# Router logits and counts move to the decay stream's PSUM bank; the early expert tiles get a third bank

**Profiler page.** One profiled execution on the slowest core, in us unless ns is written; L12 is line 12 of the kernel. 1 busy time (PEld: TensorE's weight loads), 2 busy tenths in 40 slices (PEclk: granted clock), 3 DMA queues, 4 the chain that ended last, 5 costly groups with the idle time before them and its releaser, 6 DMA issues.

```text
span 917.6 us, 17820 instructions
## 1 busy us (share of the span) xinstructions
PE 702.3 (77%) x5348; PEld 453.6 (49%) x5349; DVE 589.1 (64%) x1148; ACT 472.0 (51%) x791; POOL 498.2 (54%) x426
## 2 busy tenths in 40 slices
PE   3143668785876768676785778799999999999992
PEld 1011123231322324123241556688888888888882
DVE  5998789878697886978879273665543333333330
ACT  3243346645546554565634827367755555555550
POOL 3377678855978879688796406342222333222222
PEclk9995569686877868778777898989999999999997
DMA  6999801201121121211201223355533333332222
GB/s 209 279 269 272 216 12 33 60 12 47 41 68 50 36 68 56 64 43 34 65 24 43 66 70 79 86 149 141 152 61 48 48 49 52 48 51 47 47 23 23
DMA packets 63984, 74.30 MB, mean 81 GB/s; under 512 B 5895, under 2 KB 57646, under 8 KB 63664
## 3 DMA queue, kind: packets, MB, share of 16 engines
q1 hardware_dynamic: 51632, 57.90, 22.8%
q0 software_dynamic: 12288, 15.58, 10.2%
HBM read 31.44 MB, written 43.52 MB: 82 GB/s over the span
## 4 chain that ended last, share of the span: by engine, by line
PE 59%; DVE 21%; ACT 8%; issue 8%; DMA 1%; SPq 1%; POOL 0%; POOLq 0%; ACTq 0%; DVEq 0%
PE bank L1792 6%; PE ybank L1711 6%; PE bank L1794 6%; PE bank L1793 6%; DVE weights L1224 5%; PE pre L1724 4%; PE pre L1817 3%; PE pre L1818 3%; PE pre L1816 3%; PE ybank L1816 3%; PE ybank L1817 3%; PE ybank L1818 3%; PE bank L1653 2%; ACT arena L866 2%; PE bank L1692 2%
## 5 line engine op out<-in xcount | busy, mean ns | idle before, releaser
L764 POOL DMA_INDIRECT out<-arena x64 | 102.8, 1606 | 227.5 <-DVE arena L1523 205.7
L742 POOL TENSOR_TENSOR weights<-weights,arena 128x512 f32<-128x512 f32 x128 | 181.9, 1422 | 44.3 <-DVE weights L1230 28.7
L1792 PE MATMUL bank<-arena,weights 128*128 128x256 f16 x512 | 142.4, 278 | 15.4 <-issue 7.3
L937 ACT ACTIVATE arena<-bank 128x512 f32<-128x512 f32 x128 | 76.4, 597 | 133.5 <-PE bank L1794 129.2
L1504 DVE SCALAR_TENSOR_TENSOR arena<-arena 128x512 f16<-128x512 f32 x128 | 87.5, 691 | 85.7 <-ACT arena L941 85.5
L1793 PE MATMUL bank<-arena,weights 128*128 128x256 f16 x512 | 141.9, 277 | 0.0
L1794 PE MATMUL bank<-arena,weights 128*128 128x256 f16 x512 | 141.5, 276 | 0.0
L866 ACT ACTIVATE arena<-bank 128x504 f32<-128x504 f32 x100 | 59.3, 593 | 106.4 <-PE bank L1653 103.5
L1224 DVE TENSOR_TENSOR_SCAN weights<-arena,bank 128x512 f32<-128x512 f32 x58 | 70.2, 1210 | 57.2 <-issue 32.5
L1653 PE MATMUL bank<-arena 64*128 64x256 f16 x256 | 59.9, 322 | 54.6 <-ACT arena L866 15.7
L718 POOL TENSOR_TENSOR weights<-weights,arena 128x504 f32<-128x504 f32 x55 | 71.7, 1304 | 53.1 <-DVE weights L1224 51.3
(11 more groups left out here) (284 smaller groups left out, 1595.9 us busy)
## 6 DMA issues: line engine op xcount, KB each, us to landing
dispatch_rows<-weights SPq DMA_DIRECT2D x18, 1192.5 KB, 18.2
arena<-in_w SPq DMA_DIRECT2D x64, 256.0 KB, 4.0
arena<-dispatch_rows SPq DMA_DIRECT2D x33, 265.0 KB, 2.9
out<-rows SPq DMA_DIRECT2D x8, 512.0 KB, 3.2
weights<-in_a_log SPq DMA_DIRECT2D x1, 2048.0 KB, 11.2
weights<-level_scratch SPq DMA_DIRECT2D x1, 1024.0 KB, 5.9
out<-arena POOLq DMA_INDIRECT x64, 3.8
weights<-in_w_inT SPq DMA_DIRECT2D x2, 256.0 KB, 3.1
```

The source lines that it names most:

```text
L742: g.tensor_tensor(pair, pair, c_sb[c % 2].unsqueeze(1).to_broadcast([P, 2, PAIRS]), ALU.mult).then_inc(odd_p, 1)
L764: g.indirect_dma_start(out=out, out_offset=bass.IndirectOffsetOnAxis(tok_i[s][:, k:k + 1], 0), in_=y_sb[s][:, k, :], in_offset=None, compu ...
L1792: mm(o, wh, x_T[s][:, 0, c, :], start=(c == 0), stop=False)
```

**Timings so far.**

| | before |
|---|---|
| time, median of 3 runs | 920.02 us (919.93 to 921.04) |
| time of the profiled execution | 919.34 us |
| its span in the profile | 917.6 us |
| granted TensorE clock, mean | 0.861 |
| TensorE busy | 702.3 us (77%) |
| VectorE busy | 589.1 us (64%) |
| ScalarE busy | 472.0 us (51%) |
| GpSimd busy | 498.2 us (54%) |

**Computes.**

```
# the scan of the block
h = dA * h + dB * x_t              # per token, channel and state
y = sum(h * c_t, over the states)

# the mixture of experts
logits = x_flat @ router_w.T                      # [N, 8]
top_v, top_i = top_k(softmax(logits), 2)
for k in range(2):
    onehot = one_hot(top_i[:, k], 8)
    pos = cumsum(onehot, axis=0)[token, expert] - 1
    keep = pos < C
    slot = where(keep, expert * C + pos, E * C)
    expert_in = rows of x_flat put in their slots
    h = gelu(expert_in @ w1[expert])              # first product
    y = h @ w2[expert]                            # second product
    out += y[slot] * gate * keep
```

**Patch.** The logits and the counts become items of the decay stream: TensorE writes them to `abank` after the decay argument of step 40 and of step 45 (counted from the chunk's first), and ScalarE, not VectorE, copies them to SBUF after the exponential of that step, in its own program order. The input stream alternates between its two banks with nothing in between. The semaphores `logit_taken` and `cnt_taken` go. As no item but the inputs uses `bank[3]` any more, the first product of the tiles up to 7 goes through the banks 1, 2 and 3 in turn, and waits for the activation of three half-activations before instead of two.

```
--- before.py
+++ after.py
@@ -355,20 +355,14 @@
         e_le, e_le2 = [early_row(E_TILES * FIRST_LATE).rearrange("p (i e) -> p i e", e=FIRST_LATE) for _ in range(2)]
         e_ex, e_bel, e_local, e_row, e_row2 = [early_row(E_TILES) for _ in range(5)]
 
-        def item_bank(kind, n, k):
-            return bbank[b_bank[b_at[kind, n, k]]]
-
         def h_bank(i, b):
-            return bank[1 + b % 2] if isinstance(i, int) and i < E_TILES else bank[b]
+            return bank[1 + (4 * i + b) % 3] if isinstance(i, int) and i < E_TILES else bank[b]
 
         def y_bank(i, s):
             return ybank if isinstance(i, int) and i < E_TILES else yb[s]
 
-        def logit_bank(cp):
-            return item_bank("L", cp, 0)[:, 0:TILES * NE].rearrange("p (j e) -> p j e", e=NE)
-
-        def count_bank(cp):
-            return item_bank("N", cp, 0)[:, 0:2 * P].rearrange("p (k f) -> p k f", k=2)[:, :, 0:TILES * 2 * NE]
+        logit_bank = abank[:, 0:TILES * NE].rearrange("p (j e) -> p j e", e=NE)
+        count_bank = abank[:, 0:2 * P].rearrange("p (k f) -> p k f", k=2)[:, :, 0:TILES * 2 * NE]
 
         yb = [ybank, pre[:, 0:CHUNK], pre[:, CHUNK:2 * CHUNK]]
 
@@ -393,10 +387,9 @@
         even_v, even_p, odd_p = sem("even_v"), sem("even_p"), sem("odd_p")
         pre_ready, hb_ready, var1, std1, t1_ready, h_ready = [
             sem(k) for k in ("pre_ready", "hb_ready", "var1", "std1", "t1_ready", "h_ready")]
-        var2, std2, nrm2, x2_ready, hi_ready, logit_taken = [
-            sem(k) for k in ("var2", "std2", "nrm2", "x2_ready", "hi_ready", "logit_taken")]
-        hot_ready, cnt_taken, route_done, h_stored = [
-            sem(k) for k in ("hot_ready", "cnt_taken", "route_done", "h_stored")]
+        var2, std2, nrm2, x2_ready, hi_ready = [
+            sem(k) for k in ("var2", "std2", "nrm2", "x2_ready", "hi_ready")]
+        hot_ready, route_done, h_stored = [sem(k) for k in ("hot_ready", "route_done", "h_stored")]
         scattered = [sem(f"scattered{k}") for k in range(2)]
         w_loaded = [sem(f"w_loaded{k}") for k in range(4)]
         w_hi, w_lo = sem("w_hi"), sem("w_lo")
@@ -412,28 +405,16 @@
         NG = NCHUNK * PG
         T_SUM = 4
         L_STEP, N_STEP = 39, 43
-        AFTER_A = (("C", 0, 0), ("Z", 9, 0), ("Z", 15, 1), ("T", 37, 0), ("T", 38, 1))
-        AFTER_B = (("L", L_STEP, 0), ("N", N_STEP, 0))
+        AFTER_A = (("C", 0, 0), ("Z", 9, 0), ("Z", 15, 1), ("T", 37, 0), ("T", 38, 1), ("L", L_STEP + 1, 0),
+                   ("N", N_STEP + 2, 0))
 
         def after_decay(n):
 
             return [(kind, (n - at) // PG, k) for kind, at, k in AFTER_A
                     if (n - at) % PG == 0 and 0 <= (n - at) // PG < NCHUNK]
 
-        def after_input(n):
-
-            return [(kind, (n - at) // PG, k) for kind, at, k in AFTER_B
-                    if (n - at) % PG == 0 and 0 <= (n - at) // PG < NCHUNK]
-
         A_ORDER = [item for n in range(STEPS) for item in ([("A", n, 0)] if n < NG else []) + after_decay(n)]
-        B_ORDER = [("B", 0, 0)] + [item for n in range(STEPS)
-                                   for item in ([("B", n + 1, 0)] if n + 1 < NG else []) + after_input(n)]
         a_at = {item: k for k, item in enumerate(A_ORDER)}
-        b_at = {item: k for k, item in enumerate(B_ORDER)}
-        b_bank = [k % 2 if k <= b_at["B", NG - 1, 0] else 0 for k in range(len(B_ORDER))]
-
-        def same_bank_before(at):
-            return next((B_ORDER[k] for k in range(at - 1, -1, -1) if b_bank[k] == b_bank[at]), None)
 
 
         VEC_EVEN = [4, 9, 14]
@@ -578,7 +559,7 @@
                     sp_.wait_ge(scattered[k], 16 * 2 * TILES * ((E_CHUNK + 2 - k) // 2))
                 sp_.wait_ge(tiles_early, 1)
                 sp_.wait_ge(a_ready, a_at["A", NG - 1, 0] + 1)
-                sp_.wait_ge(b_ready, b_at["B", NG - 1, 0] + 1)
+                sp_.wait_ge(b_ready, NG)
                 for i in range(FR):
                     load_x(i, i, True)
 
@@ -890,8 +871,18 @@
             def copy_turned(cp, k):
                 act.wait_ge(a_ready, a_at["T", cp, k] + 1)
                 if cp:
-                    act.wait_ge(b_ready, b_at["L", cp - 1, 0] + 1)
+                    act.wait_ge(a_ready, a_at["L", cp - 1, 0] + 1)
                 A(x2T[k], abank[:, :].rearrange("p (j c t) -> p j c t", j=2, c=2), ACT.Copy).then_inc(a_copied, 1)
+
+            def copy_logits(cp):
+                act.wait_ge(a_ready, a_at["L", cp, 0] + 1)
+                wait(act, hot_ready, cp)
+                A(lg[:, :, :], logit_bank, ACT.Copy).then_inc(a_copied, 1)
+
+            def copy_counts(cp):
+                act.wait_ge(a_ready, a_at["N", cp, 0] + 1)
+                wait(act, route_done, cp)
+                A(counts[:, :, :], count_bank, ACT.Copy).then_inc(a_copied, 1)
 
             def weight_hi(t):
                 act.wait_ge(w_loaded[t % 4], 16 * (t // 4 + 1))
@@ -981,8 +972,12 @@
                                 copy_c(cp)
                             elif kind == "Z":
                                 copy_z(cp, k)
+                            elif kind == "T":
+                                copy_turned(cp, k)
+                            elif kind == "L":
+                                copy_logits(cp)
                             else:
-                                copy_turned(cp, k)
+                                copy_counts(cp)
                     elif main:
                         copy_ca(c, q // 2)
                     if main:
@@ -1216,12 +1211,12 @@
             def scan(c, g):
                 n_ = PG * c + g
                 dve.wait_ge(a_copied, a_at["A", n_, 0] + 1)
-                dve.wait_ge(b_ready, b_at["B", n_, 0] + 1)
+                dve.wait_ge(b_ready, n_ + 1)
 
                 before = last_user(n_, RING0, RING)
                 if before is not None:
                     dve.wait_ge(sum_done, before // 2 + 1)
-                v.tensor_tensor_scan(odd_part(n_), aslot(n_), item_bank("B", n_, 0)[:, :], 0.0, ALU.mult, ALU.add).then_inc(scan_done, 1)
+                v.tensor_tensor_scan(odd_part(n_), aslot(n_), bbank[n_ % 2][:, :], 0.0, ALU.mult, ALU.add).then_inc(scan_done, 1)
 
             def mul_even(c, g):
                 n_ = PG * c + g
@@ -1329,11 +1324,8 @@
 
             def choose(cp, i):
                 if i == 0:
-                    dve.wait_ge(b_ready, b_at["L", cp, 0] + 1)
-                    v.tensor_copy(lg[:, :, :], logit_bank(cp)).then_inc(logit_taken, 1)
+                    dve.wait_ge(a_copied, a_at["L", cp, 0] + 1)
                     return
-                if i == 1:
-                    dve.wait_ge(logit_taken, cp + 1)
                 after()
                 if i < 4:
                     first_max(lg[:, :, :], 0, i - 1)
@@ -1362,11 +1354,8 @@
             def place(cp, i):
                 flat = "p j k e -> p j (k e)"
                 if i == 0:
-                    dve.wait_ge(b_ready, b_at["N", cp, 0] + 1)
-                    v.tensor_copy(counts[:, :, :], count_bank(cp)).then_inc(cnt_taken, 1)
+                    dve.wait_ge(a_copied, a_at["N", cp, 0] + 1)
                     return
-                if i == 1:
-                    dve.wait_ge(cnt_taken, cp + 1)
                 after()
                 if i < 5:
                     done(v.tensor_tensor(seen[:, i, :], counts[:, 1, (i - 1) * 2 * NE:i * 2 * NE], seen[:, i - 1, :],
@@ -1668,27 +1657,15 @@
                 wait(pe, a_copied, a_at["Z", c, half])
                 mm(abank[:, :], small_cols(SZ + half * P, P), split_marks[:, :, pairs_of(c)], start=True, stop=True).then_inc(a_ready, 1)
 
-            def bank_free(kind, n, k):
-
-                before = same_bank_before(b_at[kind, n, k])
-                if before is not None:
-                    kind, n, k = before
-                    if kind == "B":
-                        pe.wait_ge(scan_done, n + 1)
-                    elif kind == "L":
-                        pe.wait_ge(logit_taken, n + 1)
-                    else:
-                        pe.wait_ge(cnt_taken, n + 1)
-
             def expand_b(c, g):
                 n_ = PG * c + g
                 if c == 0 and g % QG == 0:
                     pe.wait_ge(b_table_ready, g // QG + 1)
 
-                bank_free("B", n_, 0)
+                wait(pe, scan_done, n_ - 1)
                 for j in range(2):
                     cols = slice((2 * g + j) * P, (2 * g + j + 1) * P)
-                    o = item_bank("B", n_, 0)[:, j * PAIRS:(j + 1) * PAIRS]
+                    o = bbank[n_ % 2][:, j * PAIRS:(j + 1) * PAIRS]
                     mm(o, bh_table[:, cols], pair_marks[:, pairs_of(c)], start=True, stop=False)
                     last = mm(o, bl_table[:, cols], pair_marks[:, pairs_of(c)], start=False, stop=True)
                 last.then_inc(b_ready, 1)
@@ -1742,20 +1719,19 @@
                 last.then_inc(a_ready, 1)
 
             def logits(cp):
-                bank_free("L", cp, 0)
```

(20 more changed lines are left out.)

**Predicted.** VectorE was taken to set the scan loop's pace around logits and counts, and the tile list to gate TensorE later. From 920.0 us, less 2.8, plus 4.0, less 0.7, came 920.5 us, range 915 to 925.

**After the run.** The kernel now needs 0.77% more time.

The changed kernel took 928.03 us (median of 5 runs, 924.85 to 930.52), the kernel before 920.02 us in the runs beside it (919.15 to 923.59). The ratio is 1.0077, with a 95% interval from 1.0043 to 1.0112: slower by 0.8%, some 7 to 8 us. The profiled execution took 924.85 us; its span is 923.1 us, against 917.6 us. It is the fastest of the five, so the two traces account for 5.5 us; the rest of the median's 8 us lies between executions of one and the same program, which spread over 5.7 us here. The mean granted clock doesn't tell the times of the kernel before apart: of its 24 executions beside the first four experiments, the 17 at a clock of 0.827 to 0.842 have a median of 920.70 us, the 7 at 0.861 to 0.869 one of 921.18 us.

The account below looks back on a forecast made before the run.

Parts of the forecast that it names:

- the scan loop: Loop until about 505 us: VectorE saves two copies in six chunks, up to 3.3 us, less 0.5 us: gains 2.8 us.
- the counts of the last chunk: After the loop: ScalarE copies them only behind its tile step, delaying tile list and TensorE: costs 4.0 us.
- the third bank: Early tiles, after the loop: shortens TensorE's one 5.0 us wait for an activation; gains 0.7 us.
- strongest other side: Scan loop: if TensorE's 4.86 us wait delays later scans, about 1 us more per chunk, six times: about 914.5 us.

Follow-up runs that it names:

- the first four experiments: Changed kernel with input product ahead of logits (923.85 us); logits one step later (927.67 us); last counts copied by VectorE (922.47 us); early tiles in two banks (926.03 us).

**Why the prediction was wrong.**

The prediction was 920.5 us, practically no change, from three terms: the scan loop gains 2.8 us, the counts of the last chunk cost 4.0 us, the third bank gains 0.7 us. The kernel took 928.03 us against 920.02, ratio 1.0077 [1.0043, 1.0112], outside the range that ended at 925 us.

**The main cause.** Two things make the kernel slower and one makes it faster. Moving the router logits alone into the decay bank took 930.48 us against 919.58 (ratio 1.0107, +9.8 us); moving the counts alone, with the last chunk's copied by VectorE, took 915.66 us (ratio 0.9943, -5.2 us); and giving the last chunk's counts alone back to VectorE brought the changed kernel from ratio 1.0077 to 1.0026 (-4.7 us). The differences in us are worked out from the ratios. The sum of the three, 9.8 - 5.2 + 4.7 = 9.3 us, less about 0.7 us for the third bank, is 8.6 us, beside the 7 to 8 us that were measured. That it comes so close is partly luck, as each of the three is uncertain by 2 to 4 us, and the parts of the scan loop don't simply add: in the traces it lost 10.5 us with the logits alone, gained 2.8 us with the counts alone, and lost 2.4 to 4.6 us with both.

**The last counts: right in mechanism and size.** The prediction said that ScalarE would copy them only behind its tile step with four weight conversions, at 589.9 us instead of 585.9, and that the tile list and TensorE would follow 4.0 us later. In the changed kernel the copy came at 591.19 us, 3.8 us behind where VectorE would have had it (the counts were there at 587.3 us), VectorE idled 5.50 us, and TensorE stood idle for 10.49 us instead of 6.67 ahead of the tile loop. With that one copy given back to VectorE the idle time was 6.58 us and the kernel took 922.47 us.

**The scan loop: the wrong sign, and this is the step that failed.** The prediction took VectorE for the only limit around logits and counts, gave it 3.3 us for two copies fewer, and put the price of passing both items through the one decay bank at 0.5 us for the whole loop. The loop lost 4.6 us in the trace of the changed kernel and 2.4 us in two more traces of the same loop, instead of gaining 2.8 us. The two copies were also smaller than taken, 0.28 and 0.18 us, or 2.8 us in six chunks. Two facts had been missed.

First, the logits also changed their place in TensorE's program: they went one step ahead, in front of the input product that the next scan reads, and they now wait for ScalarE's exponential. TensorE waited 0.67 us, ran 1.95 us of logits and 1.07 us of state sums, and only then the input product; the step to that scan grew from 2.77 to 4.72 us, and the four steps from there on by 1.6 us per chunk, or 9.6 us in six chunks, in place of the 0.5 us in all. With the input product put in front of the logits again that step was back at 2.97 us and the kernel took 923.85 us instead of 928 (the intervals of the two ratios overlap); but the three steps behind it grew by 1.2 us, and with the logits one step later the loss for the most part only moved by a scan and the time stayed at 927.67 us. What is left over goes with TensorE's granted clock. Over these four scans the changed kernel took 13.9 to 14.5 us where the clock was 0.88 or more, against 13.2 to 13.8 in the kernel before, and with the input product in front it took 13.2 and 13.5 us at 0.87: there the order is the whole cost, about 0.7 us per chunk. Where the clock was below 0.8 the same steps took 14.7 to 16.0 us in the changed kernel and 14.3 to 15.2 us with the input product in front. The kernel before had no clock below 0.81 at these places of its trace; whether the change brought the lower clock about is not shown, and so the division of the loss stays open. The two steps with the output projection, 0.2 to 0.7 us longer per chunk in all variants, go with the clock too: in the kernel before as in the others they took 10.9 to 11.4 us at a clock of 0.84 or 0.85 and 12.0 to 12.8 us at 0.72 or 0.73.

Second, the wait of TensorE for a scan ahead of an input product, 4.9 us where it was read, was held to cost nothing, as the scans right behind it had no idle time in front. It had been read in the last chunk of the loop, where only three more scans follow. In the chunks ahead of it the same wait (4.3 to 4.9 us) left the next three scans alone and delayed the fourth: the chain of waits runs from this input product through the decay, the exponential, a copy, two table loads of ScalarE and one more input product to the first scan of the next chunk, for which VectorE waited 2.5 us. Without the counts in the input stream this wait was 0.3 us, the step 1.3 us shorter. The Trainium skill ("ScalarE: Activation LUTs", What ACT_TABLE_LOAD costs) puts one table load at about 1283 ns, and a switch of tables at about 2.66 us with a drain; the trace agrees on the load, with 1.28 us each, and shows no drain behind it: the square root starts at 277.20 us, 0.01 us after its load ends. In the kernel before ScalarE came too late to hide the first of the two, in the changed one this table was loaded 2.4 us ahead of the variance that the square root needs.

The prediction named this second effect as its strongest other side, about 1 us per chunk; the measured 1.3 us bears that out. It had the price of passing the two items through the decay bank at 0.5 us, and there the sum went wrong.

**The third bank: right in kind, and in size by the traces.** It was put at 0.7 us. The wait for an activation fell from 5.0 to 3.5 us, and was 4.9 us again with two banks; but from the end of that wait to the start of the tile loop the traces differ by only 0.6 to 1.1 us between two banks and three (51.3 against 50.7 us with ScalarE copying the last counts, 47.7 to 47.8 against 46.7 with VectorE). In the time, 926.03 us with two banks against 928.03 with three, it doesn't show.

**What to carry to other kernels.**

An item moved to another stream also changes its place in its engine's program: before pricing its own time, list what now stands behind it on that engine and who waits for that, and add the wait that the new bank brings. A wait with no idle time behind it on the next few instructions of the busy engine isn't free yet; read it in a period that another one follows, and follow the chain of waits to the end of the period, to the next point where an engine switches its work or its tables. And where an engine runs a long block in one go, ask for each small copy handed to it whether it falls behind that block once, at the end, where everything waits for it.

**What the runs showed that was not expected.**

One and the same program spreads by up to a hundredth from execution to execution: the kernel before over 7.9 us in 24 executions (915.75 to 923.62), the changed one over 5.7 us in five, the one with the input product ahead of the logits over 9.8 us in ten, in two groups near 921 and 927 us, while the one with the last counts given back stayed within 3.5 us in ten. The two groups don't go with the mean granted clock of an execution (0.812 to 0.851 in the faster, 0.804 to 0.842 in the slower).

The clock of a single stretch does show. Behind the loop, from one wait of TensorE for ScalarE to the next (530.53 to 552.35 us in the changed kernel), the eight traces hold nearly the same work (118 to 131 recorded products), and it took 21.8 to 22.0 us in the five in which the granted clock was 0.93 to 1.00, 24.9 us in the two at 0.86, and 26.1 us at 0.82, in the slowest execution of the kernel with the input product ahead. So a lower clock in this one stretch is worth 3 to 4 us, as much as the effects that are looked for here. Whether it makes the two groups isn't shown, as only one execution of each kernel has a trace.
